# First context group turned on TensorE, x normalised on ScalarE one group later, and queries quantised two tiles at a time

**Profile.** The page is one execution under the profiler, slowest core; times in us unless marked ns, Lnnn a source line. Parts: engine busy times, 40 slices in busy tenths (PEclk is TensorE's granted clock), DMA queues, the critical chain, the costliest instruction groups (busy, mean ns, idle before and its releaser), DMA issues.

```text
span 753.7 us, 15964 instructions
## 1 busy us (share of the span) xinstructions
PE 629.9 (84%) x5281; PEld 326.0 (43%) x5281; DVE 578.9 (77%) x999; ACT 451.8 (60%) x538; POOL 365.3 (48%) x379
## 2 busy tenths in 40 slices
PE   5989999766777767677767778789999999999993
PEld 1434443233343434343434346355555555555551
DVE  4777698899999999999999999775637447465330
ACT  5233336588899999999999898234435334444321
POOL 3165354535557576667675744105433453344503
PEclk8999999899999999999999999899999999999997
DMA  8878766989999999999999998258797887967804
GB/s 215 233 154 186 162 140 111 154 149 187 178 173 178 208 180 210 185 209 183 202 187 198 185 202 156 77 172 214 198 247 141 233 205 177 250 147 222 146 11 56
DMA packets 330657, 132.28 MB, mean 175 GB/s; under 512 B 305140, under 2 KB 305140, under 8 KB 330616
## 3 DMA queue, kind: packets, MB, share of 16 engines
q1 hardware_dynamic: 323440, 115.53, 72.3%
q0 software_dynamic: 7168, 16.26, 10.5%
q10 hardware_dynamic: 8, 0.01, 0.0%
HBM read 44.33 MB, written 12.06 MB: 75 GB/s over the span
## 4 chain that ended last, share of the span: by engine, by line
PE 36%; issue 21%; DVE 19%; DMA 10%; SPq 5%; ACT 5%; POOL 2%; DVEq 1%; ACTq 0%; POOLq 0%
PE psum L1443 31%; DVE spare L1186 6%; DMA work<-work 5%; ACT work L885 3%; DMA keys_region<-values_region 2%; PE psum L1559 2%; DVE spare L1177 2%; SPq L332 2%; SPq L436 2%; DMA work<-in_ctx_dram 1%; DVE values_region L1037 1%; PE psum L1521 1%; PE psum L1699 1%; DVE work L1116 1%; DVE q_amax L1111 1%
## 5 line engine op out<-in xcount | busy, mean ns | idle before, releaser
L885 ACT ACTIVATE work<-spare,exp_bias 128x2048 int16<-128x2048 f32 (+1 forms) x128 | 255.4, 1996 | 35.9 <-DVE exp_bias L1195 30.7
L1186 DVE TENSOR_SCALAR_CACHE_REDUCE spare<-psum,q_step_now 128x1024 f32<-128x1024 f32 x128 | 161.8, 1267 | 0.0
L607 POOL CAST work<-work 128x2048 int16<-128x2048 uint8 x63 | 119.1, 1890 | 87.7 <-DMA work<-work 72.6
L1177 DVE TENSOR_SCALAR_CACHE_REDUCE spare<-psum,q_step_now 128x2048 f32<-128x2048 f32 x64 | 150.1, 2345 | 0.7 <-PE psum L1559 0.7
L1559 PE MATMUL psum<-keys_region,work 128*128 128x512 f16 x256 | 75.3, 396 | 51.1 <-DVE spare L1186 27.2
L710 POOL DMA_INDIRECT work<-x_rows,slot_tok x32 | 50.0, 1564 | 105.5 <-DVE slot_w L1375 72.1
L1559 PE MATMUL psum<-keys_region,bias_hl 128*128 128x512 f16 x256 | 72.3, 384 | 32.5 <-DVE spare L1186 28.5
L722 POOL DMA_INDIRECT out_dram<-keys_region,slot_tok x32 | 51.7, 1615 | 76.2 <-ACT keys_region L961 69.1
L1443 PE MATMUL psum<-work,spare 128*128 128x480 f16 (+1 forms) x396 | 79.2, 360 | 1.9 <-DVE work L1352 1.9
L1443 PE MATMUL psum<-work,keys_region 128*128 128x480 f16 x384 | 78.9, 366 | 0.0
L1521 PEld LDWEIGHTS psum<-values_region,work 128*128 128x128 f16 x2048 | 67.5, 96 | 25.1 <-DMA work<-work 13.5
(11 more groups left out here) (217 smaller groups left out, 1000.2 us busy)
## 6 DMA issues: line engine op xcount, KB each, us to landing
spare<-in_L_ffn_Wd_dram SPq DMA_DIRECT2D x8, 1024.0 KB, 15.4
spare<-in_L_ffn_Wg_dram SPq DMA_DIRECT2D x7, 1024.0 KB, 5.8
spare<-in_L_ffn_Wu_dram SPq DMA_DIRECT2D x7, 1024.0 KB, 10.2
work<-in_ctx_dram SPq DMA_DIRECT2D x3, 1024.0 KB, 6.0
work<-work SPq DMA_TRANSPOSE x185, 3.6
resid<-in_x_dram SPq DMA_DIRECT2D x2, 1024.0 KB, 8.5
x_rows<-work SPq DMA_DIRECT2D x8, 256.0 KB, 2.3
out_dram<-work SPq DMA_DIRECT2D x8, 256.0 KB, 2.5
```

The source lines that it names most:

```text
L607: nc.gpsimd.tensor_copy(p_T_int[h % 4 // 2], pair_bytes[h % 4 // 2]).then_inc(unpacked, 1)
L885: nc.scalar.activation(last_int[h % 2] if words and h >= H - 2 else p_int[h % 4], scores, ACT.Exp, bias=exp_bias[:, h % 4:h % 4 + 1], scal ...
L1177: nc.vector.tensor_scalar(staged[h % 4], psum[:, at:at + 4, :].rearrange("p b k -> p (b k)"), q_step_now[:, h:h + 1], None, ALU.mult, ALU.min,
L1186: nc.vector.tensor_scalar(staged[h % 4][:, 1024 * c:1024 * c + 1024], psum[:, at:at + 2, :].rearrange("p b k -> p (b k)"), q_step_now[:, h ...
```

**Old kernel.**

| | before |
|---|---|
| time, median of 3 | 755.05 us |
| the profiled execution's own time | 755.5 us |
| its span | 753.7 us |
| PE busy | 629.9 us (84%) |
| DVE busy | 578.9 us (77%) |
| ACT busy | 451.8 us (60%) |
| POOL busy | 365.3 us (48%) |
| granted TensorE clock, mean | 0.976 |

**Task.**

```python
x = x + xattn(layernorm(x), ctx)       # x: 2 x 512 x 512, ctx: 2 x 1024 x 512
x = x + golden_moe(layernorm(x))       # 8 experts, not touched by the change
# xattn, 16 heads of 32, all 1024 rows of x against all 2048 rows of ctx:
q = fq_sym((x @ Wq + bq) * scale)      # int8 grid, a step for each row and head
k, v = (ctx @ Wkv + bkv)               # k: a step for each row and head
v = fq_sym(v, over all 2048 rows)      # v: a step for each column
attn = fq_unsigned(softmax(q @ k.T))
out = (attn @ v) @ Wp + bp
```

**Change tried.** Four things change, all ahead of the attention tiles. The four tiles of the first context group are transposed by TensorE, through matmuls with an identity into banks 4 to 7, and copied out by ScalarE (high parts) and VectorE (low parts), where the DMA transposed them; the first products are cut in pieces that start as halves of the weights come, with warm-up matmuls between. x is normalised by ScalarE, one group later than the keys of its old place, and its statistics are spread over four steps. The queries are quantised in pairs with one set of VectorE instructions over two banks; the queries' loop is unrolled, ScalarE cuts a pair of queries after the rounding of the next block of values, and the first attention scores wait for the last values and, from head 1 on, for all queries. The maxima of the last group's values are taken in two halves, and the router's small preparation moves ahead of the last group.

```diff
 SUBNORMAL = 2.0 ** 24
-Q_BANKS = (4, 5, 7, 3)
+Q_BANKS = (4, 5, 6, 7)
+TURNED_FIRST = ((0, 0), (0, 1), (1, 0), (1, 1), (2, 0), (3, 0), (2, 1), (3, 1))
 LN255 = float(np.log(255.0))
...
-            def key_pair(i):
+            def key_pair(i, following=True):
                 transpose_keys(i, 0)
                 transpose_keys(i, 1)
-                transpose_x(i)
-
-            transpose_ctx(0, True)
+                if following:
+                    transpose_x(i - 2)
+
...
                 if n == 0:
+                    sp.wait_ge(ctx_cut, len(FIRST))
                     load_ctx(1)
-            with sp.Fori(0, SG - 2) as g:
+            for g in range(SG - 2):
                 transpose_ctx(g + 1)
-                key_pair(2 * g)
+                key_pair(2 * g, g > 0)
                 load_ctx(g + 2)
-                key_pair(2 * g + 1)
+                key_pair(2 * g + 1, g > 0)
...
-            for b in range(2):
-                sp.wait_ge(kT_in[b], 16 * KT // 2)
-            sp.wait_ge(xT_in, 16 * QT)
-            sp.wait_ge(x_biased, QT)
-            with sp.Fori(0, QT // 2) as i:
+
...
+
+            def transpose_values(i):
                 sp.wait_ge(v_halved, i + 1)
...
+
+            transpose_x(QT - 2)
+            transpose_x(QT - 1)
+            transpose_queries(0)
+            for b in range(2):
+                sp.wait_ge(kT_in[b], 16 * KT // 2)
+            sp.wait_ge(xT_in, 16 * QT)
+            sp.wait_ge(x_biased, QT)
+            transpose_values(0)
+            for i in range(1, DK):
+                transpose_values(i)
+                transpose_queries(i)
             sp.wait_ge(vT_in, 16 * DK)
...
+            own.link(nc.gpsimd.memset(scratch[:, :], 1.0))
+            own.link(nc.gpsimd.affine_select(out=scratch[:, :], in_=scratch[:, :], compare_op=ALU.is_equal, fill=0.0,
+                                             base=0, pattern=[[1, P]], channel_multiplier=-1))
+            nc.gpsimd.tensor_copy(ident_first, scratch[:, :]).then_inc(const_ready, 1)
+            pool.wait_ge(const_ready, 4)
...
+            keys_low(1)
             pool.wait_ge(ln_summed, 1)
-            own.mark(nc.gpsimd.tensor_copy(ln_mean[:, :], ln_mv[:, :, 0]))
+            own.mark(nc.gpsimd.tensor_scalar(ln_mean[:, :], ln_mv[:, :, 0], -1.0, None, ALU.mult))
             own.link(nc.gpsimd.tensor_scalar(ln_a[:, :], ln_mv[:, :, 1], LN_EPS, None, ALU.add))
             rsqrt_steps(own, ln_a[:, :], ln_rstd[:, :], ln_b[:, :])
+            nc.gpsimd.tensor_tensor(ln_b[:, :], ln_mean[:, :], ln_rstd[:, :], ALU.mult).then_inc(ln_ready, 1)
             pool.wait_ge(bias_summed, 1)
-            own.link(nc.gpsimd.tensor_scalar(row_sum[:, :], ln_mean[:, :], float(D), bp_sum[:, 0:1], ALU.mult, ALU.add))
-            pool.sem_inc(ln_ready, 1)
+            own.link(nc.gpsimd.tensor_scalar(row_sum[:, :], ln_mean[:, :], -float(D), bp_sum[:, 0:1], ALU.mult, ALU.add))
             pool.wait_ge(small_in, 64)
-            x_low(0)
-            with pool.Fori(1, QT) as j:
+            with pool.Fori(2, QT) as j:
                 keys_low(j)
-                x_low(j)
+                x_low(j - 2)
+            x_low(QT - 2)
+            x_low(QT - 1)
+            pool.wait_ge(x_biased, QT)
...
+            def take_first(t):
+                act.wait_ge(last_turned, TURNED_FIRST.index((t, 0)) + 1)
+                nc.scalar.activation(ctx_T[:, 0, t, 0:DK, :].rearrange("p k t -> p (k t)"), bank(4 + 2 * (t % 2)), ACT.Copy).then_inc(ctxT_in[t], 8)
+
+            def normalise_x(j):
+                act.wait_ge(ln_ready, 1)
+                act.wait_ge(x_cut, j)
+                nc.scalar.activation(x_norm, resid[:, bass.ds(j, 1), :].rearrange("p a d -> p (a d)"), ACT.Identity,
+                                     bias=ln_b[:, bass.ds(j, 1)], scale=ln_rstd[:, bass.ds(j, 1)]).then_inc(x_norm_ready, 1)
+                act.wait_ge(x_norm_ready, j + 1)
+                act.wait_ge(xT_in, 16 * j)
+                nc.scalar.activation(x_hl[:, 0, :], x_norm, ACT.Copy).then_inc(x_hi, 1)
+
             first_high(0)
+            take_first(0)
             wkv_high(0, 0)
-            wkv_high(0, 1)
-            first_high(1)
             act.wait_ge(const_ready, 3)
             act.wait_ge(bias_in, 64)
             nc.scalar.activation(bias_hi[32:33, :, :], bias_raw[32:33, :, :], ACT.Copy, scale=WS).then_inc(bias_cut, 1)
+            nc.scalar.activation(bias_hl[0:1, :, :], bias_raw[0:1, :, :], ACT.Copy, scale=WS).then_inc(bias_cut, 1)
+            wkv_high(0, 1)
+            first_high(1)
+            take_first(1)
             first_high(2)
-            nc.scalar.activation(bias_hl[0:1, :, :], bias_raw[0:1, :, :], ACT.Copy, scale=WS).then_inc(bias_cut, 1)
+            take_first(2)
+            take_first(3)
             wkv_high(1, 0)
             wkv_high(1, 1)
             act.wait_ge(small_in, 64)
             nc.scalar.activation(x_norm, bp_all, ACT.Copy, accum_out=bp_sum[:, 0:1]).then_inc(bias_summed, 1)
...
-                    if b:
-                        j = 2 * g + t // 2
-                        act.wait_ge(x_norm_ready, j + 1)
-                        act.wait_ge(xT_in, 16 * j)
-                        nc.scalar.activation(x_hl[:, 0, :], x_norm, ACT.Copy).then_inc(x_hi, 1)
+                    if b and not first:
+                        normalise_x(2 * g + t // 2 - 2)
...
+            key_group(0, True, True)
+            with act.Fori(1, SG - 1) as g:
                 key_group(g, True)
             key_group(SG - 1, False)
-
-
-            act.wait_ge(v_scaled, 2)
-            act.wait_ge(wp_in, 16)
-            with act.Fori(0, QT // 2) as i:
-                nc.scalar.activation(v_i16[:, bass.ds(i, 1), :].rearrange("p a k -> p (a k)"),
-                                     v_T[:, bass.ds(i, 1), :].rearrange("p a k -> p (a k)"), ACT.Copy,
-                                     scale=v_rstep[:, bass.ds(i, 1)]).then_inc(v_rounded, 1)
-                nc.scalar.activation(wp_hl[:, 0, bass.ds(i, 1), :].rearrange("p a n -> p (a n)"),
-                                     wp_raw[:, bass.ds(i, 1), :].rearrange("p a n -> p (a n)"), ACT.Copy,
-                                     scale=v_fold[:, bass.ds(i, 1)]).then_inc(wp_hi, 1)
+            normalise_x(QT - 2)
+
+            def round_values(i):
+                nc.scalar.activation(v_i16[:, i, :], v_T[:, i, :], ACT.Copy, scale=v_rstep[:, i:i + 1]).then_inc(v_rounded, 1)
+                nc.scalar.activation(wp_hl[:, 0, i, :], wp_raw[:, i, :], ACT.Copy, scale=v_fold[:, i:i + 1]).then_inc(wp_hi, 1)
+
+            def cut_queries(i):
+                act.wait_ge(q_out, i + 1)
                 for b in range(2):
-                    act.wait_ge(q_out[b], i + 1)
                     act.wait_ge(qT_in[b], 16 * i)
                     nc.scalar.activation(q_cut[b], q_i16[b].unsqueeze(2).to_broadcast([P, H, 2, HD]), ACT.Copy
                                          ).then_inc(q_cut_ready[b], 1)
+
+            act.wait_ge(v_scaled, 2)
+            act.wait_ge(wp_in, 16)
+            round_values(0)
+            normalise_x(QT - 1)
+            round_values(1)
+            cut_queries(0)
+            round_values(2)
+            cut_queries(1)
+            round_values(3)
+            cut_queries(2)
+            cut_queries(3)
...
+            def take_first(t):
+                dve.wait_ge(last_turned, TURNED_FIRST.index((t, 1)) + 1)
+                nc.vector.tensor_copy(ctx_T[:, 0, t, DK:2 * DK, :].rearrange("p k t -> p (k t)"), bank(5 + 2 * (t % 2))).then_inc(ctxT_in[t], 8)
             first_low(0)
-            wkv_low(0)
-            first_low(1)
+            take_first(0)
+            wkv_low(0, 0)
             dve.wait_ge(bias_cut, 1)
             nc.vector.scalar_tensor_tensor(bias_hl[32:33, :, :], bias_raw[32:33, :, :], WS, bias_hi[32:33, :, :],
                                            ALU.mult, ALU.subtract).then_inc(bias_ready, 1)
+            wkv_low(0, 1)
+            first_low(1)
+            take_first(1)
             first_low(2)
-            wkv_low(1)
+            take_first(2)
+            take_first(3)
+            wkv_low(1, 0)
+            wkv_low(1, 1)
             key_steps = 3
...
-            def normalise_x(j):
-                row = resid[:, bass.ds(j, 1), :].rearrange("p a d -> p (a d)")
-                dve.wait_ge(ln_ready, 1)
-                dve.wait_ge(x_cut, j)
-                dve.sem_inc(dve_passed, 1)
-                nc.vector.tensor_scalar(x_norm, row, ln_mean[:, bass.ds(j, 1)], ln_rstd[:, bass.ds(j, 1)],
-                                        ALU.subtract, ALU.mult).then_inc(x_norm_ready, 1)
-
             def x_statistics(n, own):
-                dve.wait_ge(x_in[n], 16)
-                for t in range(n * QT // 2, (n + 1) * QT // 2):
+                dve.wait_ge(x_in[n // 2], 16)
+                for t in range(2 * n, 2 * n + 2):
                     own.mark(nc.vector.bn_stats(ln_stats[:, t, :], resid[:, t, :]))
-                if n == 1:
```

(228 more changed lines are left out.)

8 lines of the change are left out of this document (4 added, 4 removed).

**Effect.** Change in run time: -0.25%.

The changed kernel takes 752.15 us (median, 750.42 to 754.04), the kernel before in the same rounds 754.28 us: ratio 0.9975, 95% interval 0.9965 to 0.9985. It is faster by 0.25%, 1 to 3 us, where 13 us were forecast, and lies outside the range of 736 to 749. The profiled execution took 751.92 us, with a span of 750.2 us.

A forecast was written before the change was run, and what follows sets the result against it. Ahead of attention, TensorE was taken to bound the context groups, then VectorE the queries. Gains of 4.5 (start), 4 (first group's end) and 4.5 us (queries) sum to 13: 755 - 13 = 742 us, range 736 to 749.

The forecast's parts named there:

- The first products need only the cuts, 4.5 us of gain: Kernel start: turned on TensorE, first keys need only the cuts; value products still wait for weights and copies; 4.5 us gained.
- Normalising elsewhere and later removes the gap after the first group, 4 us: End of first context group: VectorE's 2.61 us and TensorE's 2.56 us waits and slow matmuls go, about 4 us.
- So the projections start near 103: Query projections: after the two earlier gains they start near 103 us instead of 111.30.
- The projections take 24 us of TensorE without waiting, and one pair behind them ends the stage: 28 us from the first projection to the scores: Query stage: eight projections of 3.0 us end at 127, one paired quantisation follows, VectorE begins scores near 131.
- the only rival I named: Query stage: values' scale stays near 119.36, ScalarE's cuts become the chain to 144 us, for 757 us; slower given 0.04.
- One pair takes 3.4 us and the scores start 4 us behind the projections: End of query stage: after projections end at 127, one quantisation of about 3.4 us, scores near 131.
- What the pairing of the queries gives by itself, put at 4 to 5 us: Query stage: the one-tile chain of 22.3 us becomes shorter than TensorE's own work, giving 4 to 5 us more.
- The attention moves with its start: Attention tiles behind the query stage: they should simply move with their start.

The follow-up runs named there:

- buffer, queue order and alternation set right: The changed kernel with tile 6 of x in its own buffer, query transposes ahead of values, ScalarE and VectorE alternating (rounding, cut; pair, narrowing): 748.77 us, ratio 0.9933.

**Why the prediction was wrong.**

The direction was right, the size was not: 742 us forecast with a range of 736 to 749, 752.15 measured. The 10 us are found in two stretches ahead of the attention: 2.5 us up to the first projection of a query tile, 7.45 us from there to the first scores.

**The main cause of the small gain, and the largest part of it that a run gave back, is a new wait of ScalarE behind the last context group.** The change makes the lead of TensorE 5.80 us at the first query projection (105.50 instead of 111.30) and then gives 2.72 us of it back, since the stretch from there to the first scores on VectorE grows from 32.73 to 35.45 us. In it ScalarE normalises the last two tiles of x, which used to be done earlier and by VectorE. They share one buffer, so their cuts wait 2.29 and 1.79 us for DMA transposes, and the first pair of queries, quantised at 116.15, is cut only at 123.66. VectorE's second pair comes behind it: it stands after a narrowing that waits 4.65 us for ScalarE, and with that narrowing moved away it waited 4.98 us for the cut itself. TensorE then waits 3.87 us and runs 12 products in 5.28 us instead of 2.75. With a second buffer for one tile of x, and nothing else changed but the waits that it needs, the stretch took 31.25 us, 4.20 less, and the kernel 749.18 us, 3.0 us less than the changed kernel; TensorE made its eight projections without waiting for VectorE. The rest of the 10 us lies in the late start (2.5 us) and in work at the end of the stage that the forecast left out (about 2.9 us, below).

Step by step:

- *The first products need only the cuts, 4.5 us of gain.* Mis-sized. The first product did start 7.1 us earlier, but the value products only 2.45 us (20.44 against 22.89), as ScalarE and VectorE copy the turned tiles before they cut the later weights, and TensorE has the turning to do (1.84 us). With the first group transposed by the DMA again and the rest left changed, the first projection came at 106.57, so about 1.07 us of the 5.80 are this part's (0.9 to 1.9, by the scatter of the traces).
- *Normalising elsewhere and later removes the gap after the first group, 4 us.* Held, a little smaller. TensorE ran without the wait of 2.56 us and the granted clock of 0.61 behind it, and with the first group left to the DMA the first projection still came 4.73 us before the old one; that run kept all the other changes ahead of it as well, so the figure is for them together. From the first value products to the first projection the changed kernel takes 85.06 us where the kernel before took 88.41, so 3.35 of the 4 us arrived.
- *So the projections start near 103.* They started at 105.50: 2.5 of the missing 10 us. The start of the kernel gave 2.45 us instead of 4.5 by then. In the last context group TensorE now waits 0.49 and 0.69 us for VectorE, where it waited 0.36 once before; VectorE does the router's small preparation ahead of those keys (89.93 to 91.57 us), which the change moved there. That the one causes the other is not shown: no run moved it back.
- *The projections take 24 us of TensorE without waiting, and one pair behind them ends the stage: 28 us from the first projection to the scores.* This is the step that failed; it took 35.45 us, 7.45 more. I took the stage for one chain through TensorE and VectorE and left ScalarE and the transposes out, although the only rival I named had ScalarE as its chain. That rival was half right: ScalarE did become a link, but by waiting and by its order, since the buffer alone, with ScalarE's work as it was, gave back 4.20 us, and with the values' scale factors ready at 113.05, not near 119.
- *One pair takes 3.4 us and the scores start 4 us behind the projections.* Too short. With buffer, queue order and alternation set right the projections ended at 129.87, 24.2 us after their start as forecast, but the scores started 6.74 us behind them (136.61): 3.66 us for the pair (129.96 to 133.62) and 2.99 us for what VectorE has left to do, of which one scaling took 1.17 us beside a GpSimd instruction and 0.21 in the kernel before. So of the 7.45 us about 2.9 were not to be had in this order of work, and the rest, 4.5, went with the waits: 35.45 against 30.92 us in that run. What the pairing of the queries gives by itself, put at 4 to 5 us, is open, as no run took it out; with the waits gone the stretch was 1.81 us shorter than in the kernel before (30.92 against 32.73), for the pairing and the new order together.
- *The attention moves with its start.* Held in the traces of the two kernels: 311.3 and 311.6 us from the first exp to the start of the last, and the spans differ by 3.5 us where the first scores differ by 3.08. The medians differ by 2.1 us; which of the two is nearer is within what executions scatter. Two other traces, with the second buffer and with the first group left to the DMA, took 314.2 and 314.9 us, as VectorE waited about 3 us once for a TensorE whose granted clock had fallen (to 0.50 from 200 to 205 us in the first), after TensorE had waited 2.10 and 1.57 us for transposes. So a start gained is passed on, but one execution can lose 3 us behind it.

A gap closed on one engine did not show by itself: with the first cut moved ahead (and the narrowing behind the second pair) TensorE's 3.87 us vanished, its last projection started at 125.98 instead of 133.27, and the kernel took 751.45 us, because the last pair of queries then waited 2.61 us for a cut, and that cut 3.45 us for transposes in one queue. The Trainium skill, in "DMA: Bandwidth & Descriptors", section "Anatomy of one DMA — SWDGE (gpsimd) path", says that DMA engines don't wait on semaphores and that such a wait is taken on the issuing sequencer before dispatch. The section follows a DMA issued from GpSimd; the transposes here are issued from SyncE. By that rule the order written in SyncE's queue decides when a finished cut can leave; the traces agree: with the queries' transposes put ahead of the values', the second pair's left at 128.11 instead of 131.38, and the last quantising started 1.95 us earlier, though the end time (750.97 us) moved less than these rounds resolve.

**What to carry to other kernels.**

When work is taken off one engine's chain, follow it to where it lands: look at the last round, where nothing is left to hide it, and at what that engine does next for others. A step that waits for a DMA of its own single buffer should not stand, in an engine's order of instructions, ahead of a step that others wait for; a second buffer for that last round was worth more here than any reordering. And sum a stage through every engine and queue in it: of two chains of nearly equal length, a repair of one alone looks worthless (TensorE's 3.87 us of waiting gone, the kernel's time within 1 us).

**What the runs showed of the hardware that was not expected.**

Some of VectorE's small instructions on SBUF stretch beside GpSimd's, and end when those end. The scaling of the values' steps, 128x4, took 0.92 and 1.10 us in the changed kernel. Its timeline, VectorE and GpSimd:

```profile
110.64 1.16 POOL L566 TENSOR_TENSOR values_region<-values_region 128x512 f16<-128x512 f32 x1 [0.78 <-ACT values_region L814]
110.90 0.92 DVE L1147 TENSOR_SCALAR v_step<-v_amax 128x4 f32<-128x4 f32 x1
...
111.76 1.27 POOL L568 TENSOR_TENSOR resid<-resid,values_region 128x512 f32 x1
111.86 0.18 DVE L1148 RECIPROCAL v_rstep<-v_step 128x4 f32<-128x4 f32 x1
...
111.95 1.10 DVE L1149 TENSOR_SCALAR v_fold<-v_step 128x4 f32<-128x4 f32 x1
```

The same instructions in the kernel before:

```profile
117.49 1.26 POOL L548 TENSOR_TENSOR resid<-resid,values_region 128x512 f32 x1
...
118.42 0.36 DVE L1090 TENSOR_SCALAR v_step<-v_amax 128x4 f32<-128x4 f32 x1
...
118.91 0.14 DVE L1092 TENSOR_SCALAR v_fold<-v_step 128x4 f32<-128x4 f32 x1
```

In the changed kernel GpSimd's two instructions end at 111.80 and 113.03, VectorE's two at 111.82 and 113.05. Before, the first took only 0.36 us, and it too ended with GpSimd's (118.78 and 118.75), which had little left; the second, with no GpSimd instruction beside it, took 0.14 us instead of 1.10. In the run with buffer and orders set, the scaling of 128x128 steps took 1.17 us (0.21 us before) and ended at 135.88, GpSimd's at 135.80. Not every instruction stretches: the reciprocal at 111.86 took 0.18 us while GpSimd's ran on. The Trainium skill, in "SBUF — State Buffer", on SBUF's two separate sides, says that VectorE and GpSimd share one pair of ports as an exclusive lock, held for a whole instruction. Such ends are what that rule would give for the instructions that need the pair; no run here took GpSimd's work away to show it.
